# Halving the groups of squares on Pool ahead of VectorE's sum, in the context statistics of a four-layer gated cross-attention kernel

## The diff under test

Pool, for each item, adds elements 0 to 63 of every group of 128 squares to elements 64 to 127 and writes 12 groups of 64 into a new tile, `cs_half`, of two buffers. VectorE then sums groups of 64 from it. ScalarE may write a buffer of squares again when Pool has read it (`halved`), no longer when VectorE has summed it; Pool may write a buffer of halves again when VectorE has summed it (`reduced`). The rest of the program is unchanged.

```diff
--- before.py
+++ after.py
@@ -272,13 +272,14 @@
         ct = core.sb("cs_ct", [KA, CS, NK], F32, ctx)
         wk = core.sb("cs_wk", [KA, D], F32, ctx)
         sq = core.sb("cs_sq", [KP, 2, KT, D], F32, ctx)
+        half = core.sb("cs_half", [KP, 2, KT, D // 2], F32, ctx)
         junk = core.sb("cs_junk", [KA, NK], F32, ctx)
         am = core.sb("cs_am", [DC, B], F32, ctx)
         n2 = core.sb("cs_n2", [KP, B * KT], F32, ctx)
         w_in, normed = core.sig("cs_w_in"), core.sig("cs_normed")
         ct_in = [core.sig(f"cs_ct_in{s}") for s in range(CS)]
-        projected, squared, reduced, maxed, summed, ones_row = (core.sig(f"cs_{n}") for n in (
-            "projected", "squared", "reduced", "maxed", "summed", "ones_row"))
+        projected, squared, halved, reduced, maxed, summed, ones_row = (core.sig(f"cs_{n}") for n in (
+            "projected", "squared", "halved", "reduced", "maxed", "summed", "ones_row"))
         with nc.Block() as block:
             @block.sync
             def _(sp):
@@ -295,6 +296,13 @@
             @block.gpsimd
             def _(pool):
                 nc.gpsimd.memset(ct[DC:KA, :, :], 1.0).then_inc(ones_row.sem, 1)
+                pool.sem_inc(halved.sem, 2)
+                with pool.Fori(0, B // CS) as i:
+                    for s in range(CS):
+                        pool.wait_ge(squared.sem, CS * i + s + 3)
+                        pool.wait_ge(reduced.sem, CS * i + s + 1)
+                        nc.gpsimd.tensor_tensor(half[:, s % 2, :, :], sq[:, s % 2, :, 0:D // 2],
+                                                sq[:, s % 2, :, D // 2:D], ALU.add).then_inc(halved.sem, 1)
 
             @block.tensor
             def _(pe):
@@ -324,7 +332,7 @@
                         nc.scalar.activation(junk[:, :], ct[:, s, :], ACT.Copy,
                                              accum_out=csum[:, bass.ds(CS * i + s, 1)]).then_inc(summed.sem, 1)
                         act.wait_ge(projected.sem, CS * i + s + CS + 1)
-                        act.wait_ge(reduced.sem, CS * i + s + 1)
+                        act.wait_ge(halved.sem, CS * i + s + 1)
                         nc.scalar.activation(sq[:, s % 2, :, :].rearrange("p j n -> p (j n)"),
                                              core.ps[0:KP, 3 * (s % 2):3 * (s % 2) + 3, :].rearrange("p b n -> p (b n)"),
                                              ACT.Square).then_inc(squared.sem, 1)
@@ -341,8 +349,8 @@
                         dve.wait_ge(ct_in[s].sem, 16 * i + 16)
                         nc.vector.tensor_reduce(am[:, bass.ds(CS * i + s, 1)], ct[0:DC, s, :], AX.X, ALU.max,
                                                 apply_absolute_value=True).then_inc(maxed.sem, 1)
-                        dve.wait_ge(squared.sem, CS * i + s + 3)
-                        nc.vector.tensor_reduce(n2[:, bass.ds((CS * i + s) * KT, KT)], sq[:, s % 2, :, :],
+                        dve.wait_ge(halved.sem, CS * i + s + 3)
+                        nc.vector.tensor_reduce(n2[:, bass.ds((CS * i + s) * KT, KT)], half[:, s % 2, :, :],
                                                 AX.X, ALU.add).then_inc(reduced.sem, 1)
                 dve.wait_ge(maxed.sem, B + CS)
                 link(nc.vector.tensor_reduce(amax[:, :], am[:, :], AX.X, ALU.max))
```

## The computation

```python
def _l2norm(x, eps=1e-12):
    n = jnp.sqrt(jnp.sum(x * x, axis=-1, keepdims=True))
    return x / jnp.maximum(n, eps)

K = context @ Wk + bk                      # (32, 1500, 128)
norm2 = jnp.sum(K * K, axis=-1)            # (32, 1500): 1/norm, with the score scale, goes into rk
# for later layers:
i_scale = jnp.maximum(jnp.max(jnp.abs(context)), 1e-08) / 127.0     # amax
csum = jnp.sum(context, axis=1)                                     # the sum over the keys
```

## Baseline

| | |
|---|---|
| time, median of 3 (lowest to highest) | 4366.79 us (4366.15 to 4369.79) |
| the profiled execution: its own time; its span | 4373.3 us; 4371.7 us |
| stretch of the touched loop, from VectorE's first reduction to the end of its last | 15.35 to 125.85 us |
| 81 to 97 us, busy of 16.00: PE; DVE; ACT; POOL | 14.11; 16.00; 14.06; 0.00 |
| the same stretch: granted TensorE clock; DMA share | 1.00; 0.63 |
| VectorE, absolute maximum of 96 x 1500 (L342), mean | 1703 ns |
| ScalarE, sum of 97 x 1500 (L324), mean | 1450 ns |
| context load `cs_ct<-in_ctxT`, from issue to landing | 4.3 us, x32 of 562.5 KB |

### Profiler output for the unedited kernel

One profiled execution on the slowest core, in us unless ns is written; L12 is line 12 of the kernel. 1 busy time (PEld: TensorE's weight loads), 2 busy tenths in 40 slices (PEclk: granted clock), 3 DMA queues, 4 the chain that ended last, 5 costly groups with the idle time before them and its releaser, 6 DMA issues. The chain is left out here.

```text
span 4371.7 us, 85152 instructions
## 1 busy us (share of the span) xinstructions
PE 3678.5 (84%) x32894; PEld 2444.3 (56%) x32894; DVE 2638.5 (60%) x3505; ACT 2052.6 (47%) x2955; POOL 1419.1 (32%) x1888
## 2 busy tenths in 40 slices
PE   7389999936279999988999997589777799989986
PEld 7267777613246666654666664267533366656663
DVE  8656666553244555425555543467545899989993
ACT  7267777701014344432443442266422477767763
POOL 0164555122422322212233220022102556656630
PEclk9689999968669999998999997799888799999997
DMA  6167777445132333312333320011001666666640
GB/s 168 49 154 171 179 170 174 116 162 213 33 78 68 84 86 84 86 48 66 89 87 83 87 68 22 29 49 47 1 18 32 147 151 153 152 141 154 151 112 15
DMA packets 197568, 434.50 MB, mean 99 GB/s; under 512 B 46219, under 2 KB 99389, under 8 KB 197100
## 3 DMA queue, kind: packets, MB, share of 16 engines
q1 hardware_dynamic: 122308, 339.43, 30.2%
q0 software_dynamic: 39424, 47.06, 5.1%
q10 hardware_dynamic: 35504, 43.39, 3.7%
HBM read 244.71 MB, written 32.67 MB: 63 GB/s over the span
## 5 line engine op out<-in xcount | busy, mean ns | idle before, releaser
L1482 DVE TENSOR_REDUCE L_mp<-ps 128x2 f32<-128x1000 f32 (+1 forms) x352 | 403.4, 1152 | 555.1 <-PE ps L1301 551.7
L1338 PE MATMUL ps<-L_p,L_cn 125*97 125x448 f32 x1536 | 639.4, 539 | 0.0
L1464 ACT ACTIVATE L_p<-ps 125x896 f32<-125x896 f32 x384 | 352.1, 917 | 607.6 <-PE ps L1326 536.0
L2158 ACT ACTIVATE L_p<-L_p 125x896 f32<-125x896 f32 x384 | 364.7, 950 | 236.0 <-DVE L_p L2211 232.2
L2194 DVE TENSOR_REDUCE L_mp<-ps 112x2 f32<-112x1000 f32 x384 | 455.4, 1190 | 7.3 <-PE ps L1971 7.3
L2211 DVE SCALAR_TENSOR_TENSOR L_p<-ps,xn 125x896 f32<-125x896 f32 x384 | 414.3, 1081 | 38.4 <-PE ps L1990 27.5
L1324 PE MATMUL ps<-L_qh,L_ch 97*125 97x448 f32 x768 | 386.0, 503 | 14.7 <-DMA L_qh<-L_mc 14.7
L1338 PEld LDWEIGHTS ps<-L_p,L_cn 125*97 125x97 f32 x1536 | 251.0, 163 | 199.2 <-issue 165.5
L1971 PE MATMUL ps<-L_ks,L_qs 96*128 96x500 bf16 x768 | 236.7, 393 | 79.1 <-DVE L_mp L2194 66.3
L1325 PE MATMUL ps<-L_ql,L_ch 96*125 96x448 f32 x768 | 284.4, 370 | 0.0
L1326 PE MATMUL ps<-L_qh,L_cl 96*125 96x448 f32 x768 | 282.7, 368 | 0.0
(11 more groups left out here) (533 smaller groups left out, 7353.4 us busy)
## 6 DMA issues: line engine op xcount, KB each, us to landing
L_ks<-L_k_part SPq DMA_DIRECT2D x288, 375.0 KB, 7.4
L_ks<-L_k_first SPq DMA_DIRECT2D x96, 375.0 KB, 6.3
moe_w<-in_L_w SPq DMA_DIRECT2D x64, 512.0 KB
L_cn<-in_ctxN SPq DMA_DIRECT2D x32, 568.4 KB
cs_ct<-in_ctxT SPq DMA_DIRECT2D x32, 562.5 KB, 4.3
L_raw<-in_ctxT SPq DMA_DIRECT2D x32, 562.5 KB, 5.0
L_cr<-in_ctxT POOLq DMA_DIRECT2D x32, 562.5 KB, 5.1
L_ch<-in_ctxT POOLq DMA_DIRECT2D x32, 562.5 KB, 4.6
```

The costliest lines, as they stand in the source:

```text
L1338: mm = nc.tensor.matmul(U[:, a, :], CN[s][:, j, :], P[:, n % 2, a * HALF:(a + 1) * HALF], start=(j == 0), stop=(j == KT - 1))
L1464: nc.scalar.activation(two(P[:, n % 2, :]), SB[n % 2], ACT.Exp).then_inc(S["exped"].sem, 1)
L1482: nc.vector.tensor_reduce(mp[:, 2 * k:2 * k + n], ps[:, bank:bank + n, 0:500], AX.X, ALU.max).then_inc(S["chunk_maxed"].sem, 1)
L2158: nc.scalar.activation(two(P[0:KP, n % 3, :]), two(P[0:KP, n % 3, :]), ACT.Exp).then_inc(S["exped"], 1)
```

## Expected

VectorE was taken to bound the touched loop at 3.28 us an item, ScalarE next at 2.77 us; 14.9 us less at the square root, minus 2 us for latencies and faster loads, left about 13 us: 4354 us, range 4347 to 4364.

## On the chip

Run time stayed within half a per cent, down by 0.38%.

The changed kernel takes 4352.65 us (median of 6, 4344.84 to 4355.05) against 4367.88 us of the kernel before (4366.15 to 4369.79), measured on the same chip: a ratio of 0.9962, 95% interval 0.995 to 0.9975 (the two medians divided give 0.9965). That is 15.2 us less, with an interval of about 11 to 22 us. The profiled execution of the changed kernel took 4354.61 us, its span 4353.0 us (before 4371.7).

What follows compares the result with a forecast made beforehand.

Steps and rivals of the forecast that it cites:

- The bottleneck: Touched loop: VectorE's two reductions per item, 1.70 and 1.74 us, set the spacing of 3.28 us, and ScalarE waits for it.
- The prices: Per item of the touched loop: VectorE's sum of 768 about 0.9 us, Pool's add of 768 an estimated 1.8 us.
- The next limit: Touched loop after the change: ScalarE binds next, with squares 2.77 us apart, as in six squares without idle time.
- the chain of latencies: Loop of square, Pool, sum, maximum, reload, projection: some 13.5 us over five items, 2.7 us each; 2 us taken off, faster loads included.
- The prediction's sum: Loop's end: last square starts at 106.7 us, square root near 111.0 us in place of 125.88, 14.9 us less.
- The strongest way to the other side: Pool and VectorE take turns at memory: 4.3 us an item, 32 us more, about 4399 us; chance of slower 0.06.

## Looking back

### Why the prediction was right, and where its sum was off

The time is 15.2 us lower, mainly because VectorE was the one engine without idle time in the touched loop, and the change took its sum from 1741 to 953 ns. The items moved from 3.28 to 2.78 us apart, where ScalarE is the busy one, and nothing else overlaps this loop. With VectorE's sum halved and no Pool at all the pace was 2.77 us and the time 4353.93 us; with Pool's add kept and VectorE's full sum put back the pace was 3.28 us and the time 4368.37 us. These two runs show the cause.

**Forecast and measurement.** The prediction was 4354 us, in a range of 4347 to 4364; 4352.65 us was measured. That the two lie 1.4 us apart is in part luck: the trace gives the change 14.2 us where the forecast took about 13, the medians lie 15.2 us apart with an interval of 11 to 22 us, and executions of one kernel spread by more than such differences.

**The bottleneck: right.** The prediction said that VectorE's two reductions of an item, 1.70 and 1.74 us, set the pace of 3.28 us. Four buffers of squares in place of two, which let ScalarE run further ahead of VectorE, left the pace at 3.28 us and the time at 4367.14 us.

**The prices: right.** About 0.9 us was expected for VectorE's shorter sum and 1.8 us for Pool's add; 0.953 and 1.822 us were measured. The second came by interpolation between two of Pool's additions in untouched stages. The Trainium skill, page "GPSIMD Engine Reference", section "3.1 Elementwise — side-by-side cycle accounting", gives 4497 ns for an f32 addition of 2048 elements; the share of 768 would be an estimate of 1.69 us. The trace has 1.82 us, and its rates of 2.32, 2.37 and 2.34 ns an element for 500, 768 and 896 elements all lie above the page's 2.20.

**The next limit: right, with less room behind it than it looks.** The prediction took ScalarE's undisturbed pace, 2.77 us, from the first six items, where VectorE had not yet held it up. The changed kernel ran at 2.78 us. When ScalarE's sum over the context tile was cut to half its columns, the pace fell only to 2.74 us, as ScalarE then waited for a projection in every item: TensorE alone needs 2.67 us an item, and five late context tiles added 1.75 us.

**The term that was mis-sized: 2 us taken off for the chain of latencies.** The prediction's sum gave 14.9 us less, and then 2 us were taken off for the loop through square, Pool, sum, maximum, reload and projection, and for loads that come faster than before. That loss hardly came. The loads landed in 4.2 us, against 4.3 before. The pace was 0.013 us above 2.77, or 0.4 us over 31 items, and from the last square to the square root it took 4.58 us where the sum had 4.3. Leaving out the 1.0 us by which the first square happened to come earlier, the change gave 12.3 us by the pace and 1.9 us at the end, 14.2 us in all. The chain was rightly put at 2.7 us per item, just below the pace of 2.77 us, and it cost little: in two of 31 spacings a context tile came late, and the squares behind it lost 0.09 and 0.37 us. Without Pool in the chain no spacing was late. The prediction charged 2 us for what cost about 0.5.

**The strongest way to the other side did not happen.** It was that Pool and VectorE hold each other up when they read the same memory. With a kernel in which Pool's adds and VectorE's full sums both read the squares, and ran beside each other for some 1.6 us of each item, the sum took 1742 ns against 1741 without Pool, and Pool's add 1822 ns. The Trainium skill, page "SBUF — State Buffer", section "Who interferes with whom", says that a VectorE instruction with at most one SBUF input, outside the modes that use two ports, does not contend with GpSimd, and names this reduction as one that never does on trn2. The trace agrees.

**Outside the loop.** The profiled executions differ by 18.7 us, 3.5 us more than the loop explains. This part lies in untouched stages, 2.5 us of it in an expert stage where the granted clock was higher (0.67 and 0.81 against 0.59 and 0.74) and two groups of matmuls took 8.0 in place of 10.6 us. From the square root to the end the six traces of this study took between 4236.8 and 4245.8 us, in no order that follows the changes, so the 3.5 us are put down to executions, not to the change; no run tests this by itself.

### What to carry to other kernels

When one engine has no idle time in a loop and the others wait for it, half of its operation can go to an idle engine, even one that is slower per element: Pool needed 1.82 us to save VectorE 0.79, and the loop paid the hop once (1.6 us at the end) while VectorE's sums came 0.5 us closer in each of 31 spacings. It has to fit: Pool's add was shorter than the item of 2.78 us. Read the next limit from items in which the old bottleneck had not yet held the others up, and charge little for a second limit that lies just below that pace (2.7 us under 2.77 us cost about 0.5 us in 31 items here). Then look at how close the others stand, because further work on the new bottleneck alone may bring almost nothing (0.04 us an item here).

### What the runs showed of the hardware

ScalarE's recorded durations grew through the loop while its pace did not change. In the run with half of the sum left out and no Pool, the square's row went from 1.45 to 1.64 us, and the row that reads the accumulator from 0.19 to 0.39 us, with squares 2.76 to 2.79 us apart throughout; when ScalarE had to wait for a projection in each item, all 32 squares took 1450 to 1453 ns. In a stretch without idle time on ScalarE the spacing of starts is what to read.

The same kernel's executions spread more than the loop's gain of 15 us when there are many of them: the kernel before ran from 4356.11 to 4376.58 us in 25 executions on one chip, with a mean granted clock of 0.915 in the fastest and 0.910 in the slowest. Such a gain is seen in the medians, one of 1.7 us only in the trace of the stage.
